# Two buffers and loops of two groups instead of four, in the message sums of a four-layer graph network

## The diff under test

In `sum_messages` the number of buffers of gathered rows, indices and attributes (`L`) is two and not four, and so is the number of groups that each engine's loop holds. The distance at which VectorE and TensorE work ahead stays two groups, and the buffers of messages and one-hots stay two.

```diff
 def sum_messages(nc, K, Dr, A, s):
-    L = 4
+    L = 2
     idx = s.sb("idx", [P, L, G], I32)
     rows = s.sb("rows", [P, L, G, D])
@@
     prior = [K.soft_count[q] for q in range(L)]
-    K.soft_count = [n + NG // L * G * 16 for n in prior]
+    K.soft_count = [n + NG // L * G * 16 for n in prior] + K.soft_count[L:]
@@ VectorE, behind its loop
             for q in range(L):
                 adds(NG - L + q, q % 2)
-                if q < 2:
+                if q < L - 2:
                     messages(NG - L + q + 2, q + 2, NG // L)
                     one_hots(NG - L + q + 2, q)
```

## What the kernel has to compute

```python
# _L3_gnn_ref; h = max(layernorm(x), 0) comes in as node_feat
e = (edge_feat @ We1 + be1) @ We2 + be2            # edge_feat: (106250, 16)
msg = jax.nn.relu(e + node_feat[src])              # one row of 128 per edge
pooled = jax.ops.segment_sum(msg, dst, num_segments=node_feat.shape[0])
h = (1.0 + eps) * node_feat + pooled
h = jax.nn.relu(_bn(h @ Wm1 + bm1, g1, b1, m1, v1)) @ Wm2 + bm2
return _bn(h, g2, b2, m2, v2)
```

## Where the time went without the edit

| | us |
|---|---|
| time, median of 3 runs (lowest to highest) | 6623.73 (6621.98 to 6625.47) |
| the profiled execution's own time | 6627.36 |
| its span in the profile | 6626.1 |
| first gather of `sum_messages` starts | 5463.53 |
| last gather of `sum_messages` starts | 6524.55 |
| window 5900 to 6000: PE, VectorE, ScalarE, GpSimd busy | 72.46, 44.97, 14.23, 75.93 of 100 |
| granted TensorE clock in that window, share of full speed | 0.50 |

### One profiled run, no edit

The page is one execution under the profiler, slowest core; times in us unless marked ns, Lnnn a source line. Parts: engine busy times, 40 slices in busy tenths (PEclk is TensorE's granted clock), DMA queues, the critical chain, the costliest instruction groups (busy, mean ns, idle before and its releaser), DMA issues. The chain is left out here.

```text
span 6626.1 us, 103954 instructions
## 1 busy us (share of the span) xinstructions
PE 3777.7 (57%) x22797; PEld 3061.6 (46%) x22798; DVE 3789.0 (57%) x8547; ACT 1441.4 (22%) x3669; POOL 3708.6 (56%) x3791
## 2 busy tenths in 40 slices
PE   5847777777779533333344444444226757777556
PEld 4635555555557333333333222222125546666455
DVE  7856666666679634343454444444388864444443
ACT  5724444444410200000011000000013321111111
POOL 0036666666631077777715777777424417777772
PEclk9958888888889755555565555555569875555667
DMA  3057777777744122222217888888934422222221
GB/s 100 3 154 232 232 231 230 233 231 232 231 100 102 45 52 53 52 52 52 52 36 234 272 272 267 268 270 268 172 92 134 133 81 58 58 58 57 58 58 41
DMA packets 906173, 920.69 MB, mean 139 GB/s; under 512 B 329848, under 2 KB 744650, under 8 KB 905994
## 3 DMA queue, kind: packets, MB, share of 16 engines
q1 hardware_dynamic: 754906, 542.66, 29.7%
q0 software_dynamic: 138544, 371.96, 18.1%
q10 hardware_dynamic: 12672, 5.51, 0.4%
HBM read 678.28 MB, written 241.47 MB: 139 GB/s over the span
## 5 line engine op out<-in xcount | busy, mean ns | idle before, releaser
L1502 POOL DMA_INDIRECT edges_kv<-kv,edges_idx x896 | 935.3, 1044 | 464.3 <-issue 269.2
L953 POOL DMA_INDIRECT by_src<-edges_rows,edges_pos x832 | 866.2, 1041 | 540.7 <-ACT edges_rows L801 276.2
L2068 POOL DMA_INDIRECT sum_rows<-table,sum_idx x832 | 808.7, 972 | 354.6 <-issue 253.3
L1258 POOL DMA_INDIRECT sum_rows<-table,sum_idx x832 | 789.6, 949 | 377.8 <-issue 252.7
L1335 PE MATMUL sum_p_sum<-sum_hot,sum_rows 128*128 128x128 f32 x1664 | 387.1, 426 | 665.4 <-DMA sum_rows<-table,sum_idx 665.4
L726 PE MATMUL edges_p_attr<-k_wekv,edges_attr 128*128 128x256 f32 x1664 | 575.8, 507 | 270.6 <-ACT edges_rows L801 270.6
L1335 PEld LDWEIGHTS sum_p_sum<-sum_hot,sum_rows 128*128 128x128 f32 x1664 | 359.5, 328 | 693.0 <-issue 693.0
L1581 DVE TENSOR_TENSOR edges_kv<-edges_kv,edges_ekv 128x1024 f32<-128x1024 f32 x224 | 264.9, 1224 | 627.3 <-DMA edges_kv<-kv,edges_idx 627.3
L2167 PE MATMUL sum_p_sum<-sum_hot,sum_msg 128*128 128x128 f32 x1664 | 382.7, 423 | 366.7 <-DVE a_acc L2127 361.1
L726 PEld LDWEIGHTS edges_p_attr<-k_wekv,edges_attr 128*128 128x128 f32 x1664 | 410.9, 259 | 348.4 <-ACT edges_rows L801 276.7
L1314 DVE TENSOR_TENSOR a_acc<-a_acc,sum_p_sum 128x128 f32 x832 | 234.1, 281 | 548.9 <-PE sum_p_sum L1335 548.1
(11 more groups left out here) (376 smaller groups left out, 7746.6 us busy)
## 6 DMA issues: line engine op xcount, KB each, us to landing
edges_ekv<-by_src SPq DMA_DIRECT2D x112, 1024.0 KB
v<-edges_kv SPq DMA_DIRECT2D x112, 512.0 KB, 4.0
sum_vv<-v SPq DMA_DIRECT2D x112, 512.0 KB, 3.8
edges_attr<-in_attr128T SPq DMA_DIRECT2D x104, 512.0 KB
edges_near<-h_in SPq DMA_DIRECT2D x832, 48.0 KB
sum_rows<-by_src SPq DMA_DIRECT2D x112, 264.0 KB, 3.0
edges_src_b<-rel SPq DMA_DIRECT2D x112, 256.0 KB
edges_dst_b<-dst SPq DMA_DIRECT2D x104, 256.0 KB
```

The source lines that it names most:

```text
L953: nc.gpsimd.indirect_dma_start(Dr.by_src0, bass.IndirectOffsetOnAxis(pos[:, q, j:j + 1], 0), rows[:, q % 2, j, :], None).then_inc(scattere ...
L1258: nc.gpsimd.indirect_dma_start(rows[:, q, j, :], None, Dr.table, bass.IndirectOffsetOnAxis(idx[:, q, j:j + 1], 0)).then_inc(fetched[q], 16)
L1502: nc.gpsimd.indirect_dma_start(kv[:, q, j, :], None, Dr.kv, bass.IndirectOffsetOnAxis(idx[:, q, j:j + 1], 0)).then_inc(fetched[q], 16)
L2068: nc.gpsimd.indirect_dma_start(rows[:, q, j, :], None, Dr.table, bass.IndirectOffsetOnAxis(idx[:, q, j:j + 1], 0)).then_inc(fetched[q], 16)
```

## Measured

New time over old: 1.0032, so close to no change.

| | before | after |
|---|---|---|
| time, median of 12 runs each | 6623.22 us | 6643.28 us |
| lowest to highest | 6618.46 to 6630.85 | 6637.75 to 6652.60 |
| span of the profiled execution | 6626.1 | 6631.1 |
| first to last gather of the stage starts | 5463.53 to 6524.55: 1061.0 | 5449.12 to 6528.74: 1079.6 |

The ratio is 1.0032, with a 95% interval of 1.0023 to 1.0041. The profiled execution of the kernel after was on the low side (6632.32 us of its own), because the stages before this one, which the change doesn't touch, ended 14.4 us earlier in it. The stage itself is 18.6 us longer, which is nearly all of the 20.06 us between the medians. So I read the stage, not the span.

What follows compares the result with a forecast made beforehand. The prediction took GpSimd's gathers to bound the changed stage. Closer waits and added branches were priced at nothing, startup and drain as unchanged, summing to 0 us: 6623.5 us forecast, range 6617 to 6631 us.

Steps and rivals of the forecast that it cites:

- the slack: GpSimd's gathers in `sum_messages`, now waiting for the group two back: 7.3 us left per group of about 10.2 us, costing nothing.
- GpSimd bounds the stage: In the changed stage, GpSimd's 832 gathers of 972 ns, each after about 0.3 us of issue time, set the pace.
- Twice as many branches cost nothing: Loops of the changed stage branch 52 times and not 26; priced at nothing, within 3 us in all.
- The sum is 0 us: Whole kernel: no gather removed, waits and branches priced at nothing, startup and drain unchanged, so no change in time.
- The way that I gave for the slower side: GpSimd's sequencer no longer runs ahead, or 26 added branches cost 0.5 us each: 13 us, 6637 us; slower by over 0.2%: 0.06.

## Afterwards

### Why the prediction was wrong: the slack was right, a second effect of the change was not seen

The main cause of the measured 20 us: each buffer of rows has a semaphore of its own, so with half the buffers the gathers count on two semaphores and not on four. With two, GpSimd loses 2.8 us once in 112 gathers (1.9 us idle and 0.9 us on a longer gather), seven times in the stage, which is 19 us. On another chip, where the kernel before took 6615.27 us, the kernel with two buffers, loops of four groups and four semaphores took 6618.08 us (ratio 0.9993 to 1.0013). With four buffers, two semaphores and gathers that wait for the group two back it took 6636.78 us (ratio 1.0015 to 1.0043). Neither the loops nor that wait makes the difference: loops of four groups with two semaphores keep the loss (ratio 1.0024 to 1.0052), and the wait with four semaphores has none (0.9994 to 1.0013). So the two semaphores bring the loss, and four take it away.

- **GpSimd bounds the stage.** Right. The stage is the sum of 832 gathers and the time before them, and what was lost there (5.7 us of busy time, 12.9 us of issue time) is the stage's 18.6 us.
- **Waiting for the group two back leaves 7.3 us of slack, so nothing is lost by it.** Right, and measured: GpSimd's sequencer, which hands the gathers over to the engine, passes a group's last wait 7.2 us ahead of its first gather (its lead; 15.2 us in the kernel before). With four buffers and that very wait, the kernel took 6621.61 us against 6618.17 us (ratio 0.9994 to 1.0013).
- **Twice as many branches cost nothing.** Right. With two buffers in loops of four groups, and so with half the branches again, the loss stayed, ratio 1.0024 to 1.0052; and in the kernel after no first gather of a loop's round was late.
- **"The sum is 0 us" is the step that failed.** The sum had the waits and the branches as its only terms, and no term for the semaphores, one for each buffer, that the gathers count on. The diff shows them go from four to two, and that is the part that costs: 19 us in the stage.
- **The way that I gave for the slower side** was a sequencer that can't run ahead any more, or branches that show, for 13 us in all, where 20 us were measured. That the price comes near is luck, since the mechanism is another: the lead does shrink from 15.2 to 7.2 us, and alone it costs nothing that can be measured. My first explanation after the result, one pause of the sequencer that 15.2 us hide and 7.2 us don't, fell with the run of four buffers that waits for the group two back. A pause is there with four semaphores too, but it takes 2.4 us, and a lead of 7.2 us hides it. With a lead of 1.8 us it does show: 6628.06 us against 6618.17 us, ratio 1.0005 to 1.0025.
- **A warning stood in the trace of the kernel before.** Its first layer scatters with two semaphores and stands still for 2.24 us before the 114th scatter and then before every 112th, seven times, while the second layer gathers with four and doesn't. I had read only the stage that the change touches. That trace alone would not have given the answer: the scatters have a lead of 0.8 us only and the second layer's gathers one of about 15 us, so the lead was a rival until the runs.

What stays open is why two semaphores make the pause long. The times fit a wait until GpSimd has finished every gather handed over, and about 2.2 us more. The stalled gather starts 2.1 to 2.2 us after the end of the one before it at all seven places, though the sequencer had a lead of 7.2 us; in the first layer, where the lead is 0.8 us, the stalled scatter starts 2.24 us after it. So the pause is 9.0 us in the one stage and 2.7 us in the other, and the 6.3 us between them are nearly what the leads differ by (6.4 us). By this a longer lead would not hide the loss; no run shows that.

A wait until the rows have landed would take as long with the gathers: a gather's rows land about 2 us after its instruction ends (5473.30 to 5475.31 us in the trace of the kernel before), and in the kernel after the last completion count came 0.08 to 0.69 us ahead of each stalled gather. The scatters of the kernel before speak against it. At six of the seven, completion counts of the scatter before came 0.5 us or more after the start of the stalled one, and at three of the six the first of its 16 counts came 0.28 to 0.52 us after it. All of this is argued from the times, not shown by a run. Nor were three semaphores tried, or gathers of fewer rows.

The Trainium skill, "DMA: Bandwidth & Descriptors" (sections "Terms", "The descriptor swizzle" and "SWDGE vs HWDGE vs iDMA"), says that GpSimd writes descriptors of 16 bytes into rings in a part of SBUF set aside for them, nine for each engine and side in its example of a transfer of 1 MiB to 128 partitions, and "SBUF — State Buffer" (section "SBUF size: 192, 224, or 256?") gives that part 16 KiB per partition. An estimate from these pages, if a gather takes nine as well and a ring fills one partition's part, is 16384 / 16 / 9 = 113.8 gathers to a full ring. The trace agrees with that as far as it goes: the first pause comes at the 114th gather of a stage. In the first layer 49 scatters of padding go ahead of the others, and there the hand-over of the eight that begin with the 65th, the 114th in all, takes 5.16 us and not 3.90 us; the next long one is 49 scatters on, at the 114th. Neither page tells of a pause or of a part that semaphores have in it.

### What to carry to other kernels

When a change halves a set of buffers, list what is indexed by the same number, semaphores above all, and ask what each does by itself. Here two buffers are as fast as four if the gathers still count on four semaphores (shown with loops of four groups, ratio 0.9993 to 1.0013), and 8 KB of SBUF per partition come free (a buffer of rows is 8 tiles of 512 bytes). Look for stalls by position and not by mean, and look at the other stages of the same kernel for one that already works in the form that the change brings; then ask what else differs there.

### What the runs showed of the hardware that was not expected

- An engine's sequencer can be far ahead of it: 12 gathers, 15.2 us, where nothing holds it up. A semaphore wait two groups back cost nothing as long as it was passed 7.2 us ahead and the gathers counted on four semaphores. The Trainium skill, "Perfetto Trace Analysis" (section "Sequencer Loop"), describes sequencers that push engine instructions into a queue; the trace agrees, with these numbers.
- That sequencer pauses at the 114th gather of the stage, and then once in 96 with four completion semaphores (2.4 us, hidden by 7.2 us of lead) and once in 112 with two. With two the pause is 9.0 us at 7.2 us of lead, of which GpSimd stands still for 1.9 us, and the next gather takes 1.84 us in place of 0.94 us; it is 2.7 us at 0.8 us of lead, in the first layer's scatters.
